# Attention stage: reciprocal roots as exp(-ln/2) on ScalarE, the norm of kk ahead of the decay sums, the gates' transpose among the first expert's products

## What was changed

Where a root and its reciprocal were needed, ACT took the square root (`Sqrt`) and DVE the `reciprocal`. Now ACT takes `Ln` and then `Exp` with scale -0.5, and DVE does no reciprocal; this is done for all four roots (the diff shows the first and that of kk, the other two are as the first). The floor of the norm of kk is now taken on the sum of squares (1e-24) before the logarithm. The square of kk moves forward in ACT's list, its sum forward in PE's list ahead of the decay sums, and its floor and the Ln and Exp ahead of the exponentials of the decay sums. In the experts' part the transpose of the gates moves behind the first expert's first two layers, and the ACT steps with it. The lists of step names change accordingly.

```diff
@@ -935,16 +935,17 @@
                     mm.then_inc(*mark("w_turn", l))
                 for l in range(2):
                     t = tiles[l]
+                    pe.wait_ge(*step("kk_sq", turn, l))
+                    pe.wait_ge(*step("sa", turn, l))
+                    pe.matmul(ps[:, 4 * l + 1, :], cs['half_sum'], t["kk_square"], start=True, stop=True).then_inc(*mark("kk_sum", l))
+                for l in range(2):
+                    t = tiles[l]
                     pe.wait_ge(*step("wT", turn, l))
                     for c in range(4):
                         mm = pe.matmul(ps[:, 4 * l, 128 * c:128 * c + 128], t["log_decay_turned"][:, 128 * c:128 * c + 128], cs['cumulate'], start=True, stop=True)
                     mm.then_inc(*mark('decay_sum', l))
                 for l in range(2):
                     t = tiles[l]
-                    pe.wait_ge(*step("kk_sq", turn, l))
-                    pe.matmul(ps[:, 4 * l + 1, :], cs['half_sum'], t["kk_square"], start=True, stop=True).then_inc(*mark("kk_sum", l))
-                for l in range(2):
-                    t = tiles[l]
                     pe.wait_ge(*step("kkd", turn, l))
                     pe.sem_inc(pe_waits, 1)
                     for hp, col in image_blocks:
...
@@ -964,7 +965,7 @@
                     mm.then_inc(*mark("p_mt", l))
                 for l in range(2):
                     t = tiles[l]
-                    pe.wait_ge(*step("kk_norm", turn, l))
+                    pe.wait_ge(*step("kk_floor", turn, l))
                     pe.sem_inc(pe_waits, 1)
                     for hp, col in image_blocks:
                         mm = pe.matmul(ps[hp, 4 * l + 1, col], t["b_decayed"][hp, col], t["r_decayed"][hp, col], start=True, stop=True)
...
@@ -1137,23 +1138,25 @@
                     pe.matmul(ps[HALF[1], 4 * l + 3, :], dn['sW3'], t["shared2_1"], start=True, stop=True).then_inc(*mark("s3", l))
                 for l in range(2):
                     t = tiles[l]
+                    hp = HALF[0]
+                    pe.matmul(ps[:, 4 * l + 0, :], up['eW1_0'][hp], t["y"][hp], start=True, stop=True).then_inc(*mark("e1a0", l))
+                for l in range(2):
+                    t = tiles[l]
+                    hp = HALF[1]
+                    pe.matmul(ps[:, 4 * l + 1, :], up['eW1_0'][hp], t["y"][hp], start=True, stop=True).then_inc(*mark("e1b0", l))
+                for l in range(2):
+                    t = tiles[l]
+                    pe.wait_ge(*step("eb0", turn, l))
+                    pe.wait_ge(*step("res_s", turn, l))
+                    pe.matmul(ps[HALF[0], 4 * l + 3, :], dn['eW2_0'], t["expert1_0"], start=True, stop=True)
+                    pe.matmul(ps[HALF[1], 4 * l + 3, :], dn['eW2_0'], t["expert1_1"], start=True, stop=True).then_inc(*mark("e2_0", l))
+                for l in range(2):
+                    t = tiles[l]
                     pe.wait_ge(*step("tgate", turn, l))
                     pe.transpose(ps[0:32, 4 * l + 2, 0:128], gates[:, l, 20, :], cs['ident']).then_inc(*mark('gate_turn', l))
                 for l in range(2):
                     t = tiles[l]
-                    hp = HALF[0]
-                    pe.matmul(ps[:, 4 * l + 0, :], up['eW1_0'][hp], t["y"][hp], start=True, stop=True).then_inc(*mark("e1a0", l))
-                for l in range(2):
-                    t = tiles[l]
-                    hp = HALF[1]
-                    pe.matmul(ps[:, 4 * l + 1, :], up['eW1_0'][hp], t["y"][hp], start=True, stop=True).then_inc(*mark("e1b0", l))
-                for l in range(2):
-                    t = tiles[l]
-                    pe.wait_ge(*step("eb0", turn, l))
-                    pe.matmul(ps[HALF[0], 4 * l + 3, :], dn['eW2_0'], t["expert1_0"], start=True, stop=True)
-                    pe.matmul(ps[HALF[1], 4 * l + 3, :], dn['eW2_0'], t["expert1_1"], start=True, stop=True).then_inc(*mark("e2_0", l))
-                for l in range(2):
-                    t = tiles[l]
+                    pe.wait_ge(*step("gate_rows", turn, l))
                     for c in range(4):
                         o = (0 * 4 + c) * 128
                         mm = pe.matmul(ps[:, 4 * l + 2, 128 * c:128 * c + 128], cs['spread'][0:32, o:o + 128], t["gate_rows"][0:32, 0:128], start=True, stop=True)
...
@@ -1358,7 +1361,11 @@
                 for l in range(2):
                     t = tiles[l]
                     act.wait_ge(*step("var1", turn, l))
-                    act.activation(t["sd"], ps[:, 4 * l + 1, :], ACT.Sqrt, bias=eps[:, 0:1]).then_inc(*mark("sd1", l))
+                    act.activation(t["sd"], ps[:, 4 * l + 1, :], ACT.Ln, bias=eps[:, 0:1]).then_inc(*mark("ln1", l))
+                for l in range(2):
+                    t = tiles[l]
+                    act.wait_ge(*step("ln1", turn, l))
+                    act.activation(t["rstd"], t["sd"], ACT.Exp, scale=-0.5).then_inc(*mark("rs1", l))
                 for l in range(2):
                     t = tiles[l]
                     act.wait_ge(*step("pr", turn, l))
...
@@ -1379,6 +1386,10 @@
                     act.activation(t["w_hidden"], ps[:, 4 * l + 3, :], ACT.Tanh).then_inc(*mark("tw", l))
                 for l in range(2):
                     t = tiles[l]
+                    act.wait_ge(*step("k0", turn, l))
+                    act.activation(t["kk_square"], t["k"], ACT.Square, scale=vec['k_k']).then_inc(*mark("kk_sq", l))
+                for l in range(2):
+                    t = tiles[l]
                     act.wait_ge(*step("pa1", turn, l))
                     act.activation(t["a_hidden"], ps[:, 4 * l + 0, :], ACT.Copy).then_inc(*mark("ta", l))
                 for l in range(2):
...
@@ -1411,9 +1422,12 @@
                     act.activation(t["log_decay_turned"], ps[:, 4 * l + 3, :], ACT.Copy).then_inc(*mark("wT", l))
                 for l in range(2):
                     t = tiles[l]
-                    act.wait_ge(*step("m_k", turn, l))
-                    act.wait_ge(*step("k0", turn, l))
-                    act.activation(t["kk_square"], t["k"], ACT.Square, scale=vec['k_k']).then_inc(*mark("kk_sq", l))
+                    act.wait_ge(*step("kk_floor", turn, l))
+                    act.activation(t["kk_norm"], t["kk_norm"], ACT.Ln).then_inc(*mark("kk_ln", l))
+                for l in range(2):
+                    t = tiles[l]
+                    act.wait_ge(*step("kk_ln", turn, l))
+                    act.activation(t["kk_recip"], t["kk_norm"], ACT.Exp, scale=-0.5).then_inc(*mark("kk_rs", l))
                 for l in range(2):
                     t = tiles[l]
                     act.wait_ge(*step("decay_sum", turn, l))
...
@@ -1495,24 +1513,24 @@
                     act.activation(gates[:, l, 2, :], gates[:, l, 1, :], ACT.Exp).then_inc(*mark("gexp", l))
                 for l in range(2):
                     t = tiles[l]
+                    act.wait_ge(*step("e1a0", turn, l))
+                    act.activation(t["expert1_0"], ps[:, 4 * l + 0, :], ACT.Relu, bias=vec['eb1_0']).then_inc(*mark("ea0", l))
+                for l in range(2):
+                    t = tiles[l]
+                    act.wait_ge(*step("e1b0", turn, l))
+                    act.activation(t["expert1_1"], ps[:, 4 * l + 1, :], ACT.Relu, bias=vec['eb1_0']).then_inc(*mark("eb0", l))
+                for l in range(2):
+                    t = tiles[l]
                     act.wait_ge(*step("tsub", turn, l))
                     act.activation(gates[:, l, 17, :], gates[:, l, 16, :], ACT.Exp).then_inc(*mark("topexp", l))
                 for l in range(2):
                     t = tiles[l]
+                    act.wait_ge(*step("e2_0", turn, l))
+                    act.activation(t["expert2"], ps[:, 4 * l + 3, :], ACT.Relu, bias=vec['eb2_0']).then_inc(*mark("ec0", l))
+                for l in range(2):
+                    t = tiles[l]
                     act.wait_ge(*step("gate_turn", turn, l))
                     act.activation(t["gate_rows"][0:32, 0:128], ps[0:32, 4 * l + 2, 0:128], ACT.Copy).then_inc(*mark("gate_rows", l))
-                for l in range(2):
-                    t = tiles[l]
-                    act.wait_ge(*step("e1a0", turn, l))
-                    act.activation(t["expert1_0"], ps[:, 4 * l + 0, :], ACT.Relu, bias=vec['eb1_0']).then_inc(*mark("ea0", l))
-                for l in range(2):
-                    t = tiles[l]
-                    act.wait_ge(*step("e1b0", turn, l))
-                    act.activation(t["expert1_1"], ps[:, 4 * l + 1, :], ACT.Relu, bias=vec['eb1_0']).then_inc(*mark("eb0", l))
-                for l in range(2):
-                    t = tiles[l]
-                    act.wait_ge(*step("e2_0", turn, l))
-                    act.activation(t["expert2"], ps[:, 4 * l + 3, :], ACT.Relu, bias=vec['eb2_0']).then_inc(*mark("ec0", l))
                 for l in range(2):
                     t = tiles[l]
                     act.wait_ge(*step("e3_0", turn, l))
...
@@ -1782,20 +1796,16 @@
```

(82 more changed lines are left out.)

## The program it belongs to

```python
    h = h + _L0_attn_ref(_layernorm(h, axis=-1), ...)
    h = h + _L0_ffn_ref(_layernorm(h, axis=-1), ...)
...
            kk = k * k_k
            kk = kk / jnp.maximum(jnp.linalg.norm(kk, axis=-1, keepdims=True), 1e-12)
...
            o = (o - mu) * jax.lax.rsqrt(var + EPS) * gn_w + gn_b
            o = o + jnp.sum(r * k * r_k, axis=-1, keepdims=True) * v
            return o * g @ W_o
...
        all_out = _experts_mlp(x, eW1, eb1, eW2, eb2, eW3, eb3)
        shared = _shared_mlp(x, sW1, sb1, sW2, sb2, sW3, sb3)
        gates = jax.nn.softmax(x @ gW + gb, axis=-1)
        topv, topi = jax.lax.top_k(gates, TOPK)
        topw = jax.nn.softmax(topv, axis=-1)
```

## Baseline

| what | value |
|---|---|
| median of three runs | 7994.64 us (7986.94 to 8002.5) |
| profiled execution, its own time | 7990.47 us |
| profiled execution, span in the trace | 7988.5 us |
| mean granted TensorE clock, share of full speed | 0.938 |
| busy, whole span: PE, DVE, ACT | 6577.1, 4832.7, 4343.7 us |
| the turn read here, from ACT's table load at its head to that of the next | 7560.43 to 7771.03, 210.6 us |
| reciprocals L1722 (first layer norm), all turns | x8, median 3324 ns |

### Profiler output for the unedited kernel

The page is one execution under the profiler, slowest core; times in us unless marked ns, Lnnn a source line. Parts: engine busy times, 40 slices in busy tenths (PEclk is TensorE's granted clock), DMA queues, the critical chain, the costliest instruction groups (busy, mean ns, idle before and its releaser), DMA issues.

```text
span 7988.5 us, 327405 instructions
## 1 busy us (share of the span) xinstructions
PE 6577.1 (82%) x142381; PEld 4228.3 (53%) x142381; DVE 4832.7 (60%) x6940; ACT 4343.7 (54%) x4449; POOL 492.7 (6%) x271
## 2 busy tenths in 40 slices
PE   6789978878888868888888788789887999977666
PEld 2777763348566633476666434676664333324444
DVE  1137779971677789914777799428776222235555
ACT  4136655531677755514777555227776888863333
POOL 0320000014000000041000000220000000000000
PEclk8899999999999989989999899989998999988888
DMA  5967769989899979898999899889997333330000
GB/s 201 317 236 273 275 255 308 313 283 323 339 385 375 382 274 313 294 315 315 382 380 384 298 314 313 293 289 391 381 384 306 138 145 140 143 89 4 4 4 4
DMA packets 476222, 2109.16 MB, mean 264 GB/s; under 512 B 63776, under 2 KB 261280, under 8 KB 379040
## 3 DMA queue, kind: packets, MB, share of 16 engines
q1 hardware_dynamic: 476064, 2106.71, 72.5%
HBM read 1295.00 MB, written 809.50 MB: 263 GB/s over the span
## 4 chain that ended last, share of the span: by engine, by line
issue 65%; PE 19%; POOL 5%; DMA 5%; ACT 4%; DVE 2%; ACTq 0%; SPq 0%; POOLq 0%; DVEq 0%
PE ps L843 5%; DMA arena<-field 4%; POOL arena L664 3%; POOL arena L663 2%; PE ps L767 2%; PE ps L852 2%; ACT arena L1256 2%; PE ps L774 1%; ACT arena L1339 1%; DVE arena L1694 1%; PE ps L859 1%; PE ps L791 1%; ACT arena L1318 0%; PE ps L743 0%; PE ps L880 0%
## 5 line engine op out<-in xcount | busy, mean ns | idle before, releaser
L1256 ACT ACTIVATE arena<-arena,norm 128x1024 f32<-128x1024 f32 x1024 | 1227.7, 1237 | 462.6 <-DMA arena<-field 461.9
L1318 ACT ACTIVATE arena<-ps,small 128x1024 f32<-128x1024 f32 x1024 | 1082.9, 1108 | 573.3 <-PE ps L774 519.1
L1634 DVE BATCH_NORM_STATS2 stats_ax<-arena 128x512 f32 (+1 forms) x2048 | 1263.5, 682 | 198.8 <-ACT arena L1318 198.7
L1263 ACT ACTIVATE arena<-arena,norm 128x1024 f32<-128x1024 f32 x784 | 910.9, 1234 | 712.0 <-DMA arena<-field 696.0
L743 PE MATMUL ps<-arena 128*128 128x128 f32 x4096 | 904.2, 389 | 180.7 <-DMA arena<-spectra 92.0
L774 PEld LDWEIGHTS ps<-cst,arena 32*64 32x64 f32 x65536 | 798.7, 133 | 442.6 <-issue 384.0
L767 PE MATMUL ps<-arena,pw 64*64 64x512 f32 x6144 | 817.0, 637 | 256.1 <-ACT arena L1318 246.3
L743 PEld LDWEIGHTS ps<-arena 128*128 128x128 f32 x4096 | 897.6, 312 | 190.2 <-issue 190.0
L1587 DVE STREAM_TRANSPOSE arena<-arena 128x1024 f32<-128x1024 f32 x784 | 907.0, 1228 | 26.2 <-ACT arena L1263 26.2
L774 PE MATMUL ps<-cst,arena 32*64 32x64 f32 x65536 | 847.3, 235 | 36.2 <-issue 36.2
L687 PE MATMUL ps<-arena,cst 64*32 64x512 f32 x6272 | 603.6, 601 | 312.2 <-DVE arena L1601 312.2
(11 more groups left out here) (321 smaller groups left out, 6125.3 us busy)
## 6 DMA issues: line engine op xcount, KB each, us to landing
arena<-field SPq DMA_DIRECT2D x448, 2048.0 KB, 9.2
field<-arena SPq DMA_DIRECT2D x256, 2048.0 KB, 12.4
arena<-spectra SPq DMA_DIRECT2D x32, 4096.0 KB, 16.7
products<-arena SPq DMA_DIRECT2D x128, 1024.0 KB, 6.3
arena<-products SPq DMA_DIRECT2D x256, 512.0 KB, 12.6
spectra<-arena SPq DMA_DIRECT2D x192, 512.0 KB, 3.9
spectra<-arena SPq DMA_DIRECT2D x16, 2048.0 KB, 7.1
arena<-in_wr SPq DMA_DIRECT2D x64, 512.0 KB, 7.4
```

The costliest lines, as they stand in the source:

```text
L1256: act.activation(v, v, func, bias=norm[:, 1:2], scale=norm[:, 0:1]).then_inc(s_h.sem, 1)
L1263: act.activation(a_x[buf][:, cols], a_y[buf][:, cols], func, bias=norm[:, 1:2], scale=norm[:, 0:1]).then_inc(a_h.sem, 1)
L1318: act.activation(c_o[1 - buf][:, o:o + 2 * BANK], ps[:, bank:bank + 2, :].rearrange("p a b -> p (a b)"), ACT.Identity, bias=layer_bias).th ...
L1634: dve.bn_stats(stats[:, (p - 1) * 8 + n, :], c_o[1 - buf][:, n * BANK:(n + 1) * BANK]).then_inc(c_bn.sem, 1)
```

## Expected

The last stage's four turns were taken as bound by a chain through PE, ACT and DVE. Savings summed to 28.7 us a turn, 115 us in four, plus about 1 us a turn for clock: 7876 us, range 7845 to 7910.

## Measured

The edit saved 1.1% of the run time.

The changed kernel took 7911.18 us (median of four runs, 7908.12 to 7913.41) beside 7998.57 us for the kernel before (median of four, 7986.94 to 8002.75). The ratio is 0.9893, 95% interval 0.9876 to 0.991: faster by 87.4 us or 1.1%. The range of the prediction ended at 7910.

What follows compares the result with a forecast made beforehand.

Steps and rivals of the forecast that it cites:

- What leaves the chain of the last stage leaves the time: Last stage, attention and experts: each turn is a chain through PE, ACT and DVE, so work removed from it shortens the time.
- A second pair of passes on ACT about 1.2 us after the first, with the set already in: At the root steps: ACT passes, 1.09 us a pair, replace DVE's 6.57 us reciprocals, the table set holding Ln already loaded.
- the first root's segment: First root of a turn: 6.5 less 1.4 us, plus part of a 1.24 us table load saved, so 5.7 us.
- the second norm's: Root at the second norm: replacing DVE's reciprocals by ACT passes saves about 5.0 us a turn.
- the case: Ln and Exp need a table load between them: 1.28 us at each root, about 5 us a turn back, near 7900.
- The root of kk: Norm of kk, readied before the decay sums: the twelve multiplies start near 7608.1 instead of 7615.09, net 6.3 us a turn.
- the square's pass on ACT: Squaring kk earlier on ACT costs some 0.7 us a turn, charged against the gain there.
- The third root: Root at the third norm: replacing DVE's reciprocals by ACT passes saves about 5.0 us a turn.
- The gates: Experts' part: expert products run during DVE's gate chain, spread0 starts at about 7729.0 instead of 7735.66, saving 6.7 us a turn.
- About 1 us a turn from a better clock: PE in the last stage: shorter gaps may keep its clock up, counted as about 1 us a turn.
- The strongest way to slower: Two loads at each root and nineteen PE steps at low clock: 41.2 against 28.7, +50 us, 8045 us; slower 0.02.
- Its other half, two loads at each root: ACT at the four roots: two table loads each, 8 x 1.28 = 10.2 us a turn, within the slower case.

## Review

### Why the prediction was wrong in size and right in kind

The main cause of the 87.4 us: four pairs of reciprocals, 6.57 us each, stood between two waits on DVE in every one of the four turns, and they left the chain. With the roots and the place of the norm of kk changed and the gates' transpose where it was, the kernel took 7936.86 us, 61.9 less than before. The rest is the transpose: moved alone it gave 7976.1 us, 22.6 less. The two sum to 84.5 us, the same within their intervals. How much of the 61.9 is due to the norm of kk standing ahead of the decay sums was not measured by itself.

Predicted were 7876 us, from 7845 to 7910, as the time before less, in each of four turns, 5.7, 6.3, 5.0, 5.0 and 6.7 us for the four roots and the gates and about 1 us for the clock. The time lies 1.2 us above the end of that range and 35 us above the 7876.

- *What leaves the chain of the last stage leaves the time.* Right. The stage shrank by 84.5 us, from 854.1 to 769.6, and the kernel by 87.4.
- *A second pair of passes on ACT about 1.2 us after the first, with the set already in.* This is the step that failed. It took Ln and Exp to be in one table set. The trace has a load of 1.28 us ahead of each Ln and another between each Ln and its Exp, nine in a turn instead of five. With Identity in place of Ln, which computes no roots but takes eight of the nine away and leaves every wait as it is, the kernel took 7878.27 us, 32.9 us less than the changed one (38.7 less in the stage) and within 2.3 of the 7876 predicted. That closeness is partly luck: by the segments of its trace it saves 30.7 us a turn against before, where 28.7 and 1 for the clock had been summed. In that run the first root's segment is 5.8 us shorter than before (5.7 predicted), the second norm's 4.7 (5.0 predicted). In the changed kernel they are 4.00 and 3.48 us shorter. The loads thus account for the miss: a term of 8 us a turn that was left out of the sum. The prediction did name the case, but priced it at 5 us a turn, the loads in the middle alone, with 7900 as its time. Measured against the run without the loads they cost 1.8 us at the first norm, 1.1 at kk, 1.2 at the second norm and 3.8 at the third: the load ahead of Ln counts too where nothing else is awaited meanwhile, the clock behind the third root came on top, and the range was centred on the other case.
- *The root of kk, 6.3 us.* It came out at 6.18 in spite of both loads, and that is luck; without them it is 7.3. Mis-sized terms cancel. The loads cost 1.1 us here, not 2.6, because the first hides behind DVE's floor of the sum, for which ACT waits 1.02 us in the run without loads. Against that, the square's pass on ACT was charged with 0.7 us and cost about 0.2 (from the first product of r to the second layer of the branch that makes the tile `a`, PE took 16.5 us instead of 16.3). Some 0.5 us more than predicted stays without an account.
- *The third root, 5.0 us.* It gave 2.63. PE's gap ahead of the logits fell from 7.06 to 4.12 us, 2.9 less. Without the loads it is 2.02 us, 5.0 less, just what was predicted; so 2.1 us of the missing 2.4 are the loads. The rest is PE's clock. The logits are at the low level (granted 0.50, 3.58 us) in both kernels, but in one turn of four the first shared layer had been faster before (3.39 against 3.76 us). Without the loads the logits took 2.26 to 3.03 us, and the segment was 6.5 us shorter than before. When four added products kept PE busy in that gap, the logits took 1.96 us and the stage was 7.6 us shorter in the profiled execution, but the kernel took 7908.91 us, no measurable difference: low stretches followed later.
- *The gates, 6.7 us, from the transpose behind the first expert's first two layers.* The mechanism and the size hold: the spread of the gates over the partitions, next on PE behind their transpose, starts 9.99 us behind the start of the shared branch's last activation instead of 16.80, 6.8 us sooner, and the transpose waited 1.05 us instead of 6.58. But the first expert's last layer then ran at the low clock, 3.68 instead of 1.98 us, about 0.85 us for each of its two tiles. So 5.93 came up to the first expert's output, and 0.50 was lost in the experts behind. The same is seen when only this part of the change is made.
- *About 1 us a turn from a better clock.* It did not come. The 64 products after the longest gap took 3.68 us both after 17.43 and after 11.65 us, and the stretch behind them 57.06 us a turn instead of 56.79.
- *The strongest way to slower, 8045 us.* It asked for PE at the low clock through the nineteen steps of 64 products that were fast before; the stretch that holds most of them did not get longer by more than 0.3 us a turn. Its other half, two loads at each root, did come.

### What to carry to other kernels

Before a function of ScalarE replaces work elsewhere, count the table loads in the order in which the engine will meet its functions, and charge each pair of different functions with a load (1.28 us here) unless a trace shows the two side by side without one; in a chain of short steps the loads took about a quarter of what the change could give (32.9 of 120.3 us). A slow DVE operation between two waits is worth its length less what replaces it (four pairs of 6.6 us gave 2.6 to 6.2 us each, and 4.7 to 7.3 without the loads), and PE work that waits for nothing belongs ahead of work that waits for a long chain of small operations. Don't count on the clock when gaps become shorter: here the low stretch came back a few steps later, even with the gap at the third root filled.

### What was not expected of the hardware

- Ln and Exp, next to each other on ACT, cost a load of 1.28 us ahead of each, 32 loads in the stage; replacing Ln by Identity took them all away and saved 32.9 us. Where ACT waits for something else meanwhile, a load hides: at the root of kk, where ACT waits 1.02 us for DVE in the run without loads, the two cost 1.1 us.
- Exp and Tanh shared a set: in the changed kernel no load stands between the Exp of the first root, the Tanh steps and the copies behind it.
- After the third root a gap of 4.12 us on PE was followed by logits at the low clock (granted 0.50, 3.58 us), one of 2.02 us by logits partly at the high one (2.26 to 3.03 us in the four turns). With the gap filled to 0.69 us the logits were fast (1.96 us), yet the products right behind them, with no gap between, took 3.65 us where the same shape takes 1.98 us elsewhere: filling the gap moved most of the low stretch and did not remove it.
- The first expert's last layer ran at the low clock (granted 0.53, 3.68 us) behind waits of 1.77, 1.05 and 0.23 us and small products, and at the high one (1.98 us) in the kernel before. In the run without the loads around the roots it was at the high clock in the second and third turn (1.98 us, behind waits of 1.76, 1.05 and 0.24 us) and at the low one in the first and fourth (3.62 and 3.78 us), the fourth behind the same waits (1.76, 1.05 and 0.23 us). So the step's own waits don't settle it, and why the turns differ stays open.
